# Another order of the early table work, and two matmul blocks of head 30 moved behind the first bank of head 31

## The edit

In the start:

- The coarse angles of heads 0 to 7 are computed by ScalarE instead of GpSimd, and their rounding to whole turns by VectorE instead of GpSimd.
- Of the late heads, ScalarE makes the coarse angles of 8 to 18 (before 8 to 23) and GpSimd those of 19 to 31 (before 24 to 31). GpSimd does so ahead of the late decays, which now wait for the first t_lo.
- The mask is one VectorE operation instead of four.
- VectorE's low half of the Toeplitz block of head 1 moves from ahead of step 0 into it, behind the masking of head 0.
- Parts of the late tables move by a few places or by one step; the product of the late tables moves from within step 4 to behind it, and its storing from step 4 to step 5.

At the end, steps 31 and 32 of TensorE have an order of their own: in step 31 the transpose of head 29 goes ahead of the ffn of head 30, and blocks 2 and 3 of the bank 0 of head 30 move behind bank 1 of head 31.

```diff
-EARLY, MIDDLE = 17, 24
+MIDDLE = 19
 # sync
+                if not inner and s == 5:
+                    store_late_k()
...
-                if not inner and s == 4:
-                    store_late_k()
 # gpsimd
-            pool.wait_ge(turn16_ready, 1)
-            coarse_turns(hs, done).then_inc(pool_step, 1)
-            pool.wait_ge(pool_step, done + 2)
-            P_.tensor_scalar(sin_c[:, hs], ang_c[:, hs], MAGIC, 1.0, ALU.add, ALU.mult).then_inc(pool_step, 1)
-            pool.wait_ge(pool_step, done + 3)
-            P_.tensor_scalar(sin_c[:, hs], sin_c[:, hs], -MAGIC, 1.0, ALU.add, ALU.mult).then_inc(whole_ready, 1)
-            done += 3
             pool.wait_ge(inv_a2_ready, 1)
...
             split_u(1, 1)
+            coarse_turns(slice(MIDDLE, H), done).then_inc(late_coarse_ready, 1)
+            done += 1
+            pool.wait_ge(t_lo_ready, 1)
             done = decays(*BATCHES[1], done)
-            coarse_turns(slice(MIDDLE, H), done).then_inc(late_coarse_ready, 1)
 # scalar
+            act.wait_ge(turn16_ready, 1)
+            coarse_angles(*BATCHES[0])
             fine_sines(0)
...
-            act.wait_ge(turn16_ready, 1)
-            coarse_angles(BATCHES[1][0], EARLY)
+            coarse_angles(BATCHES[1][0], MIDDLE)
...
             split_t(1, 1, 16)
-            coarse_angles(EARLY, MIDDLE)
...
-                last = not inner and s == H - 1
-                if here(h, inner) and not last:
+                if here(h, inner):
                     turned(h)
...
-                if last:
-                    turned(h)
 # vector, first tables
-            dve.wait_ge(whole_ready, 1)
-            coarse_rest(hs).then_inc(ang_ready, 1)
...
+            dve.wait_ge(coarse_ready, BATCHES[0][1])
+            t_c = did(coarse_whole(hs))
...
+            after(t_c)
+            coarse_rest(hs).then_inc(ang_ready, 1)
 # vector, ahead of the steps
+            dve.wait_ge(w_hi_ready, J + 1)
+            V.tensor_tensor(w_lo[:, :, L:], pick_a_ps, w_hi[:, :, L:].bitcast(f32), ALU.subtract).then_inc(w_ready, 1)
             dve.wait_ge(len_loaded, 16)
-            for j in range(J):
-                V.tensor_scalar(mask[:, j], len_i[:, :], const[:, C_STEP + j:C_STEP + j + 1], None, ALU.is_gt).then_inc(mask_ready, 1)
+            V.tensor_tensor(mask[:, :, :], len_i[:, :].rearrange("p (o b) -> p o b", o=1).broadcast_to([P, J, B]),
+                            const[:, C_STEP:C_STEP + J].rearrange("p (j o) -> p j o", o=1).broadcast_to([P, J, B]),
+                            ALU.is_gt).then_inc(mask_ready, 1)
+            t_f = did(fine_turns(late))
             dve.wait_ge(first_block_hi, 1)
             V.tensor_tensor(t_lo[:, 0, 0:P], t_raw[:, 0, 0:P], t_hi[:, 0, 0:P].bitcast(f32), ALU.subtract).then_inc(first_block_lo, 1)
-            t_f = did(fine_turns(late))
+            after(t_f)
+            t_f = did(fine_offset(late))
+            after(t_f)
+            t_f = did(fine_whole(late))
             dve.wait_ge(t_hi_ready, 1)
             V.tensor_tensor(t_lo[:, 0, P:], t_raw[:, 0, P:], t_hi[:, 0, P:].bitcast(f32), ALU.subtract).then_inc(t_lo_ready, 1)
             after(t_f)
-            t_f = did(fine_offset(late))
-            dve.wait_ge(w_hi_ready, J + 1)
-            V.tensor_tensor(w_lo[:, :, L:], pick_a_ps, w_hi[:, :, L:].bitcast(f32), ALU.subtract).then_inc(w_ready, 1)
-            dve.wait_ge(t_hi_ready, 2)
-            V.tensor_tensor(t_lo[:, 1], t_raw[:, 1], t_hi[:, 1].bitcast(f32), ALU.subtract).then_inc(t_lo_ready, 1)
-            after(t_f)
-            t_f = did(fine_whole(late))
-            after(t_f)
             fine_rest(late).then_inc(ang_ready, 1)
 # vector, step: in the masking of head s
                     if not inner and s == 0:
-                        table_step[0] = did(coarse_whole(late))
+                        dve.wait_ge(t_hi_ready, 2)
+                        V.tensor_tensor(t_lo[:, 1], t_raw[:, 1], t_hi[:, 1].bitcast(f32), ALU.subtract).then_inc(t_lo_ready, 1)
...
+                    if not inner and s == 4:
+                        dve.wait_ge(sin_ready, 4)
+                        coarse_side(late).then_inc(table_ready, 1)
+                    if not inner and s == 5:
+                        late_k_out()
...
-                if not inner and s == 3:
-                    dve.wait_ge(sin_ready, 4)
-                    coarse_side(late).then_inc(table_ready, 1)
-                if not inner and s == 4:
-                    late_k_out()
 # tensor, step
+                if not inner and s == H - 1:
+                    convolve(s, p, inner)
+                    turn_z(s - 2, p, inner)
+                    ffn(s - 1, q, 1, range(J), inner)
+                    experts(s - 2, p, inner)
+                    ffn(s - 1, q, 0, range(2), inner)
+                    return
+                if not inner and s == H:
+                    ffn(s - 1, q, 1, range(J), inner)
+                    turn_z(s - 2, p, inner)
+                    ffn(s - 2, p, 0, range(2, J), inner)
+                    ffn(s - 1, q, 0, range(2), inner)
+                    experts(s - 2, p, inner)
+                    ffn(s - 1, q, 0, range(2, J), inner)
+                    return
...
-                if not inner and s == 4:
-                    pe.wait_ge(table_ready, 4)
-                    k_products(late_k_ps, 2, G)
...
                 step(s, s % 2, False)
+                if s == 4:
+                    pe.wait_ge(table_ready, 4)
+                    k_products(late_k_ps, 2, G)
```

More of the change, by code:

```diff
@@ L184, in s4d_lora_ffn @@
         k_stored = [sem(f"k_stored{n}") for n in range(3)]
-        coarse_ready, late_coarse_ready, whole_ready = sem("coarse_ready"), sem("late_coarse_ready"), sem("whole_ready")
+        coarse_ready, late_coarse_ready = sem("coarse_ready"), sem("late_coarse_ready")
         first_block_loaded, first_block_hi, first_block_lo = (
@@ L364, in coarse_turns @@
                 return P_.tensor_scalar(ang_c[:, hs], ang_c[:, hs], const[:, C_OFF:C_OFF + 1], 1.0, ALU.add, ALU.mult)
-            pool.wait_ge(turn16_ready, 1)
-            coarse_turns(hs, done).then_inc(pool_step, 1)
-            pool.wait_ge(pool_step, done + 2)
-            P_.tensor_scalar(sin_c[:, hs], ang_c[:, hs], MAGIC, 1.0, ALU.add, ALU.mult).then_inc(pool_step, 1)
-            pool.wait_ge(pool_step, done + 3)
-            P_.tensor_scalar(sin_c[:, hs], sin_c[:, hs], -MAGIC, 1.0, ALU.add, ALU.mult).then_inc(whole_ready, 1)
-            done += 3
             pool.wait_ge(inv_a2_ready, 1)
+            pool.wait_ge(pool_step, done)
             P_.tensor_tensor(gain[:, :, :], gain[:, :, :],
@@ L721, in _ @@
             after(t_f)
-            t_f = did(fine_offset(late))
-            dve.wait_ge(w_hi_ready, J + 1)
-            V.tensor_tensor(w_lo[:, :, L:], pick_a_ps, w_hi[:, :, L:].bitcast(f32), ALU.subtract).then_inc(w_ready, 1)
-            dve.wait_ge(t_hi_ready, 2)
-            V.tensor_tensor(t_lo[:, 1], t_raw[:, 1], t_hi[:, 1].bitcast(f32), ALU.subtract).then_inc(t_lo_ready, 1)
-            after(t_f)
-            t_f = did(fine_whole(late))
-            after(t_f)
             fine_rest(late).then_inc(ang_ready, 1)
-            dve.wait_ge(mask_ready, J)
+            dve.wait_ge(mask_ready, 1)
             dve.wait_ge(bias_ready, 1)
@@ L749, in step @@
                 if here(h, inner):
-                    dve.wait_ge(ffn_done, 2 * h + 1)
+                    dve.wait_ge(ffn_done, 2 * h if not inner and h == H - 1 else 2 * h + 1)
                     V.tensor_tensor(logit[:, p], ffn_ps[:, p, 1, LG0:LG0 + E], logit_bias[:, :], ALU.add).then_inc(logit_ready, 1)
@@ L765, in step @@
                     residual(s - 3)
+                if not inner and s == 2:
+                    b_rows = slice(LORA_K - 2, LORA_K)
+                    V.scalar_tensor_tensor(lora_b[b_rows, :], lora_b[b_rows, :].bitcast(f32), const[b_rows, C_LAST:C_LAST + 1],
+                                           b_raw[b_rows, :], ALU.mult, ALU.add).then_inc(lora_b_ready, 1)
                 if here(s, inner):
@@ L770, in step @@
                     if not inner and s == 0:
-                        dve.wait_ge(coarse_ready, MIDDLE - BATCHES[1][0])
-                        dve.wait_ge(late_coarse_ready, 1)
-                        table_step[0] = did(coarse_whole(late))
+                        dve.wait_ge(t_hi_ready, 2)
+                        V.tensor_tensor(t_lo[:, 1], t_raw[:, 1], t_hi[:, 1].bitcast(f32), ALU.subtract).then_inc(t_lo_ready, 1)
                     if not inner and s == 1:
[L775 to L778, removed]
+                        after(table_step[0])
+                        coarse_rest(late).then_inc(ang_ready, 1)
                     if not inner and s == 2:
@@ L788, in step @@
                 if not inner and s == 0:
-                    after(table_step[0])
-                    coarse_rest(late).then_inc(ang_ready, 1)
+                    dve.wait_ge(coarse_ready, MIDDLE)
```

(17 more changed lines are left out.)

## The computation

```python
# x (128, 32, 512); H = 32 heads, N = 64 modes, L = 512
mask = arange(L) < length[:, None]                       # (128, L)
u_m  = x * mask[:, None, :]
dtA  = (-exp(log_A_real) + 1j * A_imag) * exp(log_dt)[:, None]
Cs   = Cc * (exp(dtA) - 1.0) / A
K    = 2.0 * einsum('hn,hnl->hl', Cs, exp(dtA[:, :, None] * arange(L))).real
y    = causal_convolution(u_m, K)                        # by FFT of length 2L
y    = (y + u_m * D[:, None]) * mask[:, None, :]
base = einsum('bth,oh->bto', y, W_base) + b_base
z    = einsum('bth,erh->bter', y, lora_A[active])        # 4 experts of rank 8
alpha = softmax(log(prior + EPS) + y @ router_W.T + router_b)
out  = x + base + sum_e alpha_e * (z_e @ lora_B_e) * SCALING
```

## Baseline

| what | value |
|---|---|
| time, median of 3 runs | 204.18 us (204.09 to 204.19) |
| the profiled execution, its own time | 204.0 us |
| its span in the profile | 202.2 us |
| granted TensorE clock, mean | 0.994 |
| busy: TensorE matmul | 184.8 us (91%) |
| busy: VectorE | 122.8 us (61%) |
| busy: ScalarE | 97.6 us (48%) |
| busy: GpSimd | 94.9 us (47%) |

### Its profile

The page is one execution under the profiler, slowest core; times in us unless marked ns, Lnnn a source line. Parts: engine busy times, 40 slices in busy tenths (PEclk is TensorE's granted clock), DMA queues, the critical chain, the costliest instruction groups (busy, mean ns, idle before and its releaser), DMA issues.

```text
span 202.2 us, 4455 instructions
## 1 busy us (share of the span) xinstructions
PE 184.8 (91%) x1346; PEld 175.1 (87%) x1346; DVE 122.8 (61%) x340; ACT 97.6 (48%) x290; POOL 94.9 (47%) x101
## 2 busy tenths in 40 slices
PE   0679469998999999999999999999999999999992
PEld 0377259988999999999999999999999999999991
DVE  4998998985545555555555555555555555555553
ACT  2369477544354444455555445544554444444331
POOL 4856804962455555555555444444444445555000
PEclk9999999999999999999999999999999999999997
DMA  4930753373496756666656666666666575743332
GB/s 110 254 123 12 251 156 107 85 227 107 113 352 192 246 160 212 191 197 188 200 199 205 188 188 194 207 207 207 207 193 219 181 212 181 206 158 104 104 105 107
DMA packets 20949, 35.68 MB, mean 176 GB/s; under 512 B 3482, under 2 KB 4282, under 8 KB 20812
## 3 DMA queue, kind: packets, MB, share of 16 engines
q1 hardware_dynamic: 20940, 35.57, 57.0%
HBM read 27.09 MB, written 8.47 MB: 176 GB/s over the span
## 4 chain that ended last, share of the span: by engine, by line
PE 75%; DVE 19%; issue 2%; ACT 1%; DMA 1%; DVEq 0%
PE ffn_ps L880 44%; PE conv_ps L866 25%; PE ffn_ps L897 4%; DVE w_lo L712 2%; PE zt_ps L890 2%; DVE sin_f L677 1%; DVE conv_ps L768 1%; DVE o_sb L742 1%; DVE amp L686 1%; DMA modes<-modes_in 1%; DVE mask L715 1%; DVE c_lo L787 1%; DVE sin_f L680 1%; DVE ex_q L552 1%; ACT c_hi L510 1%
## 5 line engine op out<-in xcount | busy, mean ns | idle before, releaser
L380 POOL TENSOR_TENSOR u_lo<-u_raw,u_hi 128x512 fp32r<-128x512 f32 x31 | 40.9, 1319 | 85.4 <-ACT u_hi L427 82.3
L880 PE MATMUL ffn_ps<-w_hi,c_hi 128*128 128x292 f32 (+1 forms) x256 | 78.3, 306 | 2.8 <-DVE c_lo L787 1.8
L880 PE MATMUL ffn_ps<-w_hi,c_lo 128*128 128x292 f32 (+1 forms) x256 | 74.0, 289 | 0.0
L880 PE MATMUL ffn_ps<-w_lo,c_hi 128*128 128x292 f32 (+1 forms) x256 | 73.6, 288 | 0.0
L880 PEld LDWEIGHTS ffn_ps<-w_hi,c_hi 128*128 128x128 f32 x256 | 48.2, 188 | 3.4 <-issue 3.2
L880 PEld LDWEIGHTS ffn_ps<-w_lo,c_hi 128*128 128x128 f32 x256 | 48.4, 189 | 0.0
L880 PEld LDWEIGHTS ffn_ps<-w_hi,c_lo 128*128 128x128 f32 x256 | 48.1, 188 | 0.0
L787 DVE TENSOR_TENSOR c_lo<-conv_ps,c_hi 128x512 fp32r<-128x512 f32 x32 | 22.1, 691 | 41.8 <-ACT c_hi L510 41.8
L384 POOL TENSOR_TENSOR t_lo<-t_raw,t_hi 128x512 fp32r<-128x512 f32 x30 | 40.0, 1335 | 0.5 <-ACT t_hi L431 0.5
L501 ACT ACTIVATE z_t<-zt_ps 98x128 fp32r<-98x128 f32 x32 | 8.9, 277 | 42.4 <-PE zt_ps L890 42.4
L866 PE MATMUL conv_ps<-u_hi,t_lo 128*128 128x512 f32 (+1 forms) x124 | 25.0, 323 | 0.0
(11 more groups left out here) (141 smaller groups left out, 184.9 us busy)
## 6 DMA issues: line engine op xcount, KB each, us to landing
u_raw<-u_in SPq DMA_DIRECT2D x32, 256.0 KB, 3.4
x_sb<-x_in SPq DMA_DIRECT2D x32, 256.0 KB, 3.1
out<-o_sb SPq DMA_DIRECT2D x32, 256.0 KB, 2.1
t_raw<-kpad SPq DMA_DIRECT2D x31, 256.0 KB, 3.7
w_raw<-wt_in SPq DMA_DIRECT2D x1, 1024.0 KB, 6.9
lb<-lb_in SPq DMA_DIRECT2D x1, 256.0 KB
la<-la_in SPq DMA_DIRECT2D x1, 256.0 KB
t_raw<-kpad SPq DMA_DIRECT2D x1, 192.0 KB, 3.5
```

What stands on the lines that cost most here:

```text
L380: P_.tensor_tensor(u_lo[:, p], u_raw[:, p], u_hi[:, p].bitcast(f32), ALU.subtract).then_inc(u_lo_ready, 1)
L880: mm = nc.tensor.matmul(ffn_ps[:, p, bank, 0:cols.stop - cols.start], cc[:, p, j * P:(j + 1) * P], w[:, j, cols], start=(n == 0 and j == 0 ...
```

## Forecast, written ahead of the run

TensorE was taken to bound the kernel from about 29 us, VectorE to set the first ffn matmul before that. 204.18 - 1.2 (start, 1.8 less waits of 0.4 and 0.2) + 0.1 (end) = 203.1 us, range 202.2 to 204.2 us.

## On the chip

Run time went down by 1.1%.

The changed kernel takes 202.57 us (median of 17 executions, 200.68 to 204.48) against 204.37 us (204.09 to 205.10, 17 executions) before: a ratio of 0.9888, interval 0.9869 to 0.9907. The ratio leaves out the three executions of the changed kernel that lie over 1.5% above its fastest one, so it says a little more than the medians. The change gains 1.1%, about twice the 0.5% that was forecast.

What follows compares the result with a forecast made beforehand.

Steps and rivals of the forecast that it cites:

- the first ffn matmul from 29.36 us to 27.5 us: Start: VectorE's shorter way to head 0's masking, put near 25.3 us, brings TensorE's first ffn matmul 1.8 us earlier.
- one mask operation in place of four: Start, VectorE: four mask operations take 1.79 us; making one of them saves about 1.0 us ahead of head 0's masking.
- danger: GpSimd's late decays push head 2's u_lo and t_lo past TensorE's need; with the end's full wait 204.8 us; slower: chance 0.11.
- The t_lo of head 1 behind the masking of head 0: Start, VectorE: this 0.68 us operation leaves the way to head 0's masking and runs while ScalarE rounds c_hi.
- TensorE works almost without a pause: From about 29 us on; so a change in the start counts only if it moves the first ffn matmul.
- a cost of 0.2 us: After the start: TensorE waits about 0.2 us more for the late table work ahead of the late products.
- 0.4 us at the transpose of head 1: Near 41.3 us in the kernel before: hardly any slack, so with t_lo moved there TensorE waits about 0.4 us.
- a wait of 0.4 us at the transpose of head 29: End: the transpose goes ahead of ffn matmuls starting at 190.29 us, but its rows are written until 190.69 us.
- a loss of 0.1 us in all: End: net plus 0.1 us, the 0.4 us wait less what head 31's earlier router takes back.
- the taking back: End: head 31's router starts earlier and takes back most of the 0.4 us wait at head 29's transpose.
- -1.8 + 0.6 + 0.1 = -1.1 us: Whole kernel: start 1.8 us earlier, waits of 0.4 and 0.2 us after it, plus 0.1 us at the end.

## Looking back

### Why the prediction came out too small

The way was right and the size was not: 203.1 us were forecast, a gain of 0.5%, and the kernel gained 1.1%. The main cause of the measured gain is that VectorE's chain lost what held it up in two places. In the start, what stands ahead of the masking of head 0 hardly runs beside GpSimd's late table work any more: with the old order of that work put back, the first ffn matmul came 2.01 us later and the kernel took 2.8 us more. In step 4 a table multiplication of 2.07 us no longer stands ahead of an output sum that TensorE waits for: moved alone, the late table work made the kernel before 1.1 us faster. A fall of TensorE's clock then took back about half of what the whole change is worth without it.

**The start: the place was right, the reason incomplete.** The prediction brought the first ffn matmul from 29.36 us to 27.5 us, chiefly by one mask operation in place of four (1.0 us). It came at 27.91 us. The 1.0 us is real as long as GpSimd's late decays (4.4 us of work) run beside the mask: there the four operations took 1.79 us in the kernel before, and the single one took 0.82 us. But the change also moves the decays away, and then the four take only 0.92 us and the first ffn matmul comes 0.21 us later with them than with one; that the decays had made them slow is read from this and was not run by itself.

The larger part of the gain in the start is GpSimd's. In the changed kernel with five matmuls added that hold its clock up (200.92 us), the decays were put back ahead of the late coarse angles. VectorE's operations grew (0.28 to 0.91 us and 0.55 to 1.24 us beside the decays, 0.35 to 1.04 us beside the coarse angles), the first ffn matmul came 2.01 us later and the kernel took 203.70 us, close to the kernel before (ratio 0.9992, interval 0.9964 to 1.0020). The prediction named the decays only as a danger, and read durations of the kernel before as if they belonged to the operations. The danger itself did not come: GpSimd's t_lo of head 2 was done at 31.31 us, and TensorE came to it at 32.24 us.

That 27.5 us lies near 27.91 us is in part luck: with the clock held it was 26.74 us, 2.62 us earlier than before and not 1.8 us, and the clock, which the prediction left out, cost 1.17 us of it.

The Trainium skill, page "SBUF — State Buffer", section "Who interferes with whom", says that VectorE and GpSimd share a pair of SBUF ports, and that a VectorE instruction with two SBUF inputs contends with a GpSimd instruction that reads SBUF. These traces agree for t_lo and the turns, but not for the single mask operation, which has two SBUF inputs and took 0.82 us with the decays beside it and 0.80 us with GpSimd at work only in its first 0.26 us.

What the start gains by the first coarse angles, now made by ScalarE and rounded by VectorE, no run isolates. VectorE's mask starts no earlier than before (20.65 us against 20.51 us).

**The t_lo of head 1 behind the masking of head 0.** The prediction counted its 0.68 us. Put back ahead of the masking it costs 1.31 us at the first ffn matmul and 2.1 us in the time (203.01 against 200.92 us), as VectorE also waits 0.66 us there for ScalarE's t_hi.

**The step that failed most: "TensorE works almost without a pause" from 29 us on.** It did not: in step 4 of the kernel before it waited 0.77 us for the output sum of head 1, which stood behind a table multiplication of 2.07 us. The prediction counted the late table work as a cost of 0.2 us; it was a gain of 1.03 us. With that work alone moved, the kernel took 203.31 us instead of 204.40 us (ratio 0.9947, interval 0.9925 to 0.9970), and the wait was gone. In the new place GpSimd is idle, and the multiplication takes 0.94 us.

**What step 3 gives back.** Forecast were 0.4 us at the transpose of head 1. The convolution of head 3 is still 1.44 us earlier than before, that of head 4 only 0.97 us. The size was right, the place was not. About 0.1 us stands right behind GpSimd's t_lo of head 3, which ended at 37.60 us, and the rest is TensorE's wait for the output sum of head 0. The trace puts this wait down to ScalarE, which loaded a table and made the first exponential only at 32.34 us, behind the late coarse sines, so that VectorE waited 0.91 us for it instead of 0.46 us; no run isolates it.

**The clock, which the prediction left out.** In the changed kernel TensorE's granted clock fell to 1.2 GHz from about 23.9 to 27.3 us, after a stretch in which it had been busy for only 1.89 of 3.5 us. With five matmuls added ahead of and in that stretch the clock stayed at 2.4 GHz, the first ffn matmul came 1.17 us earlier and the median of four executions was 200.92 us instead of 202.57 us. In 20 of 22 executions of kernels with these matmuls on top of the change the mean clock was 0.993 or more, in 5 of 17 without them. So where the clock held, the change was worth about 3.5 us by the medians (204.4 to 200.9 us) and 3.2 us by the profiled spans (202.2 to 199.0 us), and the clock took back about half of that. This also explains most of the spread of the changed kernel: executions at a mean clock of 0.998 and more took 200.68 to 201.16 us, those at 0.988 to 0.991 took 202.38 to 203.49 us. It does not explain all: with the added matmuls one execution took 202.57 us at 0.997. Why the clock falls in one execution and not in another stays open; the kernel before had been busy for 1.14 us of the same 3.5 us, and in its profiled execution the clock did not fall. The Trainium skill, page "TensorE: Matmul & The Clock Gate", section "What's actually happening", says that the lower clock is the default, that activity releases it, and that the point where it changes varies from run to run. These executions agree in so far as their mean clocks differ, from 0.978 to 1.000, with nothing changed in the kernel.

**The end.** Forecast were a wait of 0.4 us at the transpose of head 29 and a loss of 0.1 us in all, as head 31's earlier router would take the rest back. The wait is 0.34 us, and 0.29 us of it stays: with the end alone changed, the way from the last convolution to the last experts matmul took 10.30 us instead of 10.02 us. The step that failed is the taking back. In the changed kernel the transpose of head 31 comes at once behind the last ffn matmul (196.12 us), its rows having been ready since 195.59 us; an earlier router buys nothing once TensorE's own work is what comes last.

**The sum.** In the profiled executions: -1.45 + 0.48 - 1.03 + 0.03 + 0.29 = -1.68 us at the last experts matmul, where the forecast had -1.8 + 0.6 + 0.1 = -1.1 us.

### What to carry to other kernels

Before a duration from a trace goes into a sum, look at what the other engines did beside it: VectorE's operations of 0.28 and 0.35 us read 0.91 and 1.04 us here while GpSimd worked on SBUF, and the larger gain came from moving GpSimd's work, not from making VectorE's smaller. Two changes that remove the same delay do not add up: one mask operation in place of four takes 1.0 us less beside GpSimd's decays and 0.1 us less without them. Look for an engine's waits before calling it busy throughout; a single wait of 0.77 us, with what hung on it, was worth 1.1 us of 204. And where a start is shortened, look at what the old wait had been hiding: here it was a fall of TensorE's clock, and a few matmuls that do nothing, put into the gaps, gave 1.65 us back, while in the kernel that still had its wait the same matmuls made the median 1.4 us worse.

### What was not expected of the hardware

- TensorE's clock costs by place. A fall to 1.2 GHz of 3.4 us cost 1.6 us where TensorE set the pace (30.6 to 34.0 us in the kernel before with five matmuls added). A fall from 23.2 to 26.6 us, ahead of a wait for VectorE, cost nothing at the first ffn matmul, which came at 29.29 us instead of 29.36 us (the kernel before with its late table work moved).
- A mean clock below 1 need not mean a fall that matters. The 0.994 of the kernel before comes from its last 2.4 us, behind the last matmul.
- VectorE is slowed beside GpSimd by operation. The last table multiplication took 2.07 us in a place where GpSimd worked beside it and 0.94 us in one where it was idle; the four mask operations 1.79 and 0.92 us; the single mask operation 0.82 and 0.80 us, that is, hardly at all.
- The granted clock reads 1.00 from the first microsecond on, though the twelve warm-up matmuls of 512 columns started 0.44 us apart in the changed kernel (14.85 to 19.71 us), which is the pace of 1.2 GHz (512 / 1.2 GHz = 0.43 us). In a start the spacing of matmuls tells more than that column.
